# Gated linear attention with a feed-forward layer: another order of SyncE's requests and VectorE's work, and three weight slabs asked for by ScalarE

### What is the reference?

```python
xn = layernorm(x)
q, k = elu(xn @ Wq) + 1, elu(xn @ Wk) + 1
v = xn @ Wv
a = sigmoid(xn @ Wa + ba + 2)
# for each head and token:
S = a * S + outer(k, v);  z = a * z + k
attn = (q @ S) / (q . z + 1e-6)
x = x + attn @ Wo
x = x + (layernorm(x) @ CB.T) * (SCB / 127) + bias
```

### What does the change do?

SyncE's step has another order. `load_pair` becomes `load_rows` and `load_columns`: the rows are requested behind the spread of the decays in the odd step, the columns behind the second spread of the decays and ahead of the products. `spread_norm` is cut in two: `store_norm` opens the even step, and the spread comes ahead of the products instead of behind them. On VectorE `x_lo(1)` and `elu_k(1, 0)` swap places and stand ahead of `normalised(0)`. In the first two steps the splits and the statistics move, and the slabs 3, 4 and 5 are requested by ScalarE on its own queue, between its first splits.

```diff
--- before.py
+++ after.py
@@ -367,7 +367,7 @@
             sp.dma_start(wa_raw[:, :, :], Wa.rearrange("(k p) h -> p k h", p=128)).then_inc(small_loaded, 16)
             for c in range(2):
                 sp.dma_start(ba_c[L * c:L * c + H, :], ba.rearrange("(h a) -> h a", a=1)).then_inc(small_loaded, 16)
-            for n, u in enumerate(order):
+            for n, u in enumerate(order[:NU // 2]):
                 for kt in range(KT):
                     sp.dma_start(raw[KT * n + kt], slab(u)[:, kt, :]).then_inc(raw_loaded[n], 16)
             def output_weights():
@@ -456,7 +456,7 @@
                                      pT[L * c:L * c + H, :]).then_inc(decay_stored, 16)
                     sp.wait_ge(decay_stored, p64[1])
 
-                def load_pair():
+                def load_rows():
 
                     for s in range(2):
                         later = row(sp, i + 3 + s)
@@ -464,6 +464,9 @@
                         if not exists(i):
                             sp.wait_ge(xnT_ready[s], 1)
                         sp.dma_start(xt[s][:, :], x_rows[bass.ds(later, C), :]).then_inc(x_loaded[s], 16)
+
+                def load_columns():
+
                     sp.wait_ge(xT_lo_ready[1], pairs[1])
                     sp.wait_ge(z_ready, pairs[1])
                     at = (pair + 2) * DM
@@ -473,41 +476,53 @@
                     sp.dma_start(xT_in[:, :, :], xT_rows[bass.ds(at, DM), :].rearrange("(k p) c -> p k c", p=128))\
                         .then_inc(xT_loaded, 16)
 
+                def store_norm():
+
+                    sp.wait_ge(rstd_ready, pairs[1])
+                    sp.dma_start(norm_rows, moments[:, :, :].rearrange("p s a -> p (s a)")).then_inc(norm_stored, 16)
+
                 def spread_norm():
 
-                    sp.wait_ge(rstd_ready, pairs[1])
+                    sp.wait_ge(norm_stored, p16[0])
                     wait(sp, xT_normal, pairs[-1])
-                    sp.dma_start(norm_rows, moments[:, :, :].rearrange("p s a -> p (s a)")).then_inc(norm_stored, 16)
-                    sp.wait_ge(norm_stored, p16[0])
                     sp.dma_start(bias_b[:, :], norm_rows.rearrange("(q c) m -> q (c m)", q=1).broadcast_to([128, 4 * C]))\
                         .then_inc(norm_loaded, 16)
 
+                gates = b == 1 and exists(i + 1)
+                second = isinstance(i, int) and i == 0
                 if isinstance(i, int) and i == NC - 3:
                     output_weights()
+                if b == 0 and exists(i + 2) and not second:
+                    store_norm()
                 if exists(i):
                     spread_decays(1, this)
                 if b == 0 and exists(i + 1):
                     spread_decays(0, coming)
+                if b == 1 and exists(i + 3):
+                    load_rows()
                 if exists(i - 2):
                     store_rows(1, i - 2, one[-2])
-                if b == 1 and exists(i + 1):
+                if gates:
                     store_decays()
                     if not exists(i):
                         sp.wait_ge(w_lo_ready, KT)
                     spread_decays(0, coming)
-                wait(sp, qs_ready[1], one[-1] if exists(i - 1) else None)
-                wait(sp, qs_ready[0], one[0] if exists(i) else None)
-                wait(sp, pc_ready, one[0] if exists(i) else None)
+                    if exists(i + 3):
+                        load_columns()
+                if b == 0 and exists(i + 2):
+                    if second:
+                        store_norm()
+                    spread_norm()
+                if exists(i - 1):
+                    sp.wait_ge(qs_ready[1], one[-1])
                 if exists(i):
+                    sp.wait_ge(qs_ready[0], one[0])
+                    sp.wait_ge(pc_ready, one[0])
                     spread_products(1, this)
                 if exists(i + 1):
                     spread_products(0, coming)
-                if b == 0 and exists(i + 2):
-                    spread_norm()
                 if exists(i - 1):
                     store_rows(0, i - 1, one[-1])
-                if b == 1 and exists(i + 3):
-                    load_pair()
                 if isinstance(i, int) and i == NC - 2:
                     for r in range(2):
                         sp.wait_ge(attn_stored[r], 64)
@@ -627,10 +642,18 @@
                 for kt in range(KT):
                     act.activation(w_hi[:, order[n], kt, :], raw[KT * n + kt], ACT.Copy).then_inc(w_hi_ready, 1)
 
+            def load_slab(n):
+
+                for kt in range(KT):
+                    act.dma_start(raw[KT * n + kt], slab(order[n])[:, kt, :]).then_inc(raw_loaded[n], 16)
+
             split_hi(0)
+            load_slab(3)
             for s in range(2):
                 first_x_hi(s)
+            load_slab(4)
             split_hi(1)
+            load_slab(5)
 
             def output_weights_hi(h):
                 act.wait_ge(q_unit_ready[2 * h + 1], NC // 2)
@@ -754,10 +777,12 @@
                         split_hi(2)
                         exp_logits()
                     q_parts(0)
+                    if not first:
+                        chunk_decay()
+                    q_parts(1)
                     if first:
                         split_hi(3)
-                    chunk_decay()
-                    q_parts(1)
+                        chunk_decay()
                     copy_v(0)
                 elif b == 1 and exists(i):
                     chunk_decay()
@@ -1024,16 +1049,20 @@
                 if gates and not first:
                     x_lo(0, pairs[1], xT_in[:, :, tokens(0)])
                     decays()
+                if second:
+                    x_stats(x16[1])
+                    dve.wait_ge(stats_ready, pairs[1])
+                    x_moments(pairs[1])
+                    split_lo(4)
+                if exists(i):
+                    if gates:
+                        x_lo(1, pairs[1], xT_in[:, :, tokens(1)])
+                    elu_k(1, 0)
                 if exists(i - 1):
                     normalised(0)
                 if isinstance(i, int) and i == NC - 1:
                     output_weights_lo(1)
-                if second:
-                    split_lo(4)
                 if exists(i):
-                    elu_k(1, 0)
-                    if gates:
-                        x_lo(1, pairs[1], xT_in[:, :, tokens(1)])
                     decay_matrix(1)
                     if second:
                         split_lo(5)
@@ -1045,25 +1074,20 @@
                         split_lo(2)
                         decays()
                     elu_q(0, 0)
-                    if first:
-                        split_lo(3)
                     decay_matrix(0)
                     if normal:
                         x_stats(x16[2])
                         dve.wait_ge(stats_ready, pairs[2])
                         dve.wait_ge(norm_stored, x16[0])
                     elu_q(1, 1)
+                    if first:
+                        split_lo(3)
                     if normal:
                         x_moments(pairs[2])
                 elif exists(i + 1):
                     elu_q(2, 1)
                     decay_matrix(0)
-                    if second:
-                        x_stats(x16[1])
-                        dve.wait_ge(stats_ready, pairs[1])
                     elu_q(3, 0)
-                    if second:
-                        x_moments(pairs[1])
                     elu_k(0, 1)
                 if isinstance(i, int) and i == NC - 3:
                     output_weights_lo(0)
```

### What did one profiled run look like?

One profiled execution on the slowest core, in us unless ns is written; L12 is line 12 of the kernel. 1 busy time (PEld: TensorE's weight loads), 2 busy tenths in 40 slices (PEclk: granted clock), 3 DMA queues, 4 the chain that ended last, 5 costly groups with the idle time before them and its releaser, 6 DMA issues. The chain is left out here.

```text
span 2284.8 us, 71079 instructions
## 1 busy us (share of the span) xinstructions
PE 2097.7 (92%) x28424; PEld 1800.9 (79%) x28424; DVE 1457.7 (64%) x3308; ACT 679.5 (30%) x1288; POOL 307.7 (13%) x367
## 2 busy tenths in 40 slices
PE   6898898899999998899999998999879999999999
PEld 5777787778888887788888887888768888888887
DVE  6566666676666766666667666666655555555554
ACT  4233333333333333333333333333421111111111
POOL 0121111111221111111211111112010000000000
PEclk9999999999999999999999999999989999999999
DMA  5323233333323233223222333233333333333332
GB/s 167 85 81 84 79 94 97 90 84 88 92 79 83 83 92 107 82 86 90 84 81 81 87 94 102 83 88 98 106 120 111 110 112 119 113 115 110 110 111 87
DMA packets 204592, 220.81 MB, mean 97 GB/s; under 512 B 31360, under 2 KB 146560, under 8 KB 204544
## 3 DMA queue, kind: packets, MB, share of 16 engines
q1 hardware_dynamic: 204544, 220.13, 31.6%
HBM read 168.59 MB, written 51.44 MB: 96 GB/s over the span
## 5 line engine op out<-in xcount | busy, mean ns | idle before, releaser
L1188 PE MATMUL G<-w_hi,xT_hi 128*128 128x512 f32 x1024 | 417.9, 408 | 6.0 <-DVE xT_lo L818 4.6
L1188 PE MATMUL G<-w_lo,xT_hi 128*128 128x512 f32 x1024 | 408.1, 399 | 0.0
L1188 PE MATMUL G<-w_hi,xT_lo 128*128 128x512 f32 x1024 | 405.3, 396 | 0.0
L1188 PE MATMUL G<-xT_hi,w_hi 128*128 128x256 f32 x1024 | 292.0, 285 | 28.4 <-DVE xT_lo L818 27.3
L1188 PE MATMUL G<-xT_lo,w_hi 128*128 128x256 f32 x1024 | 289.7, 283 | 0.0
L1188 PE MATMUL G<-xT_hi,w_lo 128*128 128x256 f32 x1024 | 289.7, 283 | 0.0
L682 ACT ACTIVATE relu_t<-G 128x512 f32<-128x512 f32 x256 | 152.7, 596 | 456.7 <-PE G L1188 456.7
L1188 PEld LDWEIGHTS G<-w_hi,xT_hi 128*128 128x128 f32 x1024 | 198.5, 194 | 50.5 <-DVE xT_lo L818 5.0
L1188 PEld LDWEIGHTS G<-w_hi,xT_lo 128*128 128x128 f32 x1024 | 197.3, 193 | 43.7
L1188 PEld LDWEIGHTS G<-xT_hi,w_hi 128*128 128x128 f32 x1024 | 196.1, 191 | 42.3 <-issue 41.1
L1188 PEld LDWEIGHTS G<-w_lo,xT_hi 128*128 128x128 f32 x1024 | 198.7, 194 | 36.9
(11 more groups left out here) (131 smaller groups left out, 3744.9 us busy)
## 6 DMA issues: line engine op xcount, KB each, us to landing
abc<-decay_rows SPq DMA_DIRECT2D x256, 128.0 KB, 3.1
pbc<-product_rows SPq DMA_DIRECT2D x256, 128.0 KB, 3.0
attn_rows<-attn SPq DMA_DIRECT2D x512, 64.0 KB, 2.0
at_rows<-attn_rows SPq DMA_DIRECT2D x64, 512.0 KB, 3.3
xt<-in_x SPq DMA_DIRECT2D x64, 256.0 KB, 2.7
x_in<-in_x SPq DMA_DIRECT2D x64, 256.0 KB, 3.4
out_rows<-xt SPq DMA_DIRECT2D x64, 256.0 KB, 2.0
xT_in<-in_xT SPq DMA_DIRECT2D x31, 512.0 KB, 5.0
```

Source lines behind the costliest of these rows:

```text
L1188: made = nc.tensor.matmul(to, lhs, rhs, start=(n == 0), stop=(n == len(passes) - 1))
```

### How fast was the old version?

| | before |
|---|---|
| median of 3 runs | 2289.2 us (2288.9 to 2291.93) |
| profiled execution, own time | 2286.59 us |
| its span | 2284.8 us |
| mean granted clock of TensorE | 0.96 |
| TensorE busy | 2097.7 us (92%) |
| VectorE busy | 1457.7 us (64%) |
| ScalarE busy | 679.5 us (30%) |
| GpSimd busy | 307.7 us (13%) |
| pbc request, size and time to landing | 128 KB, 3.0 us |
| xt request | 256 KB, 2.7 us |
| xT_in request | 512 KB, 5.0 us |

### What was expected?

The prediction took TensorE, busy 92% of the span, as the bound. It summed 55 (scores' wait), 43 (clock) and 25 (xT_lo) to 123 us, taking 2289.2 to 2166 us, range 2130 to 2220 us.

### Did it help?

Faster: a run takes 4.3% less time than it did.

| | before | changed |
|---|---|---|
| median of 4 runs each | 2290.27 us (2288.9 to 2291.93) | 2192.41 us (2188.77 to 2194.45) |
| ratio, 95% interval | | 0.9571 (0.9554 to 0.9587) |
| span of the profiled execution | 2284.8 us | 2189.5 us |
| TensorE busy | 2097.7 us | 2046.0 us |
| the rest of the span | 187.1 us | 143.5 us |

The change takes 97.9 us off the median, 4.3%. Between the two spans 95.3 us went. Of these 43.6 us were idle time of TensorE and 51.7 us busy time, with the same 28424 matmuls in both. The clock accounts for nearly all of the busy time that went. An estimate: for each microsecond of the span, TensorE's busy time is multiplied by the share of the clock that was missing in it, and the products are added up; they come to 70.6 us before and 22.5 us after, 48.1 us less.

A forecast was written before the change was run, and what follows sets the result against it.

The forecast's parts named there:

- The late rows hold the scores, and an earlier request frees them.: Odd step: SyncE requests rows xt last, VectorE stands 4.71 us for them; requested before the stores, statistics wait for nothing.
- The wait is paid for twice, through the clock: 1.4 us in each of 30 pairs, 43 us.: Scores after the qT wait: 2.85 us of work at clock 0.50 takes half without the long wait, saving 43 us.
- The columns in front of pbc make it about 1 us later.: SyncE's requests: the 512 KB load of xT_in now stands before pbc, estimated to make pbc about 1 us later.
- So the scores start near 1064.7 and most of the wait goes: about 55 of 70.5 us.: Scores' wait for qT: ScalarE's work after pbc takes some 3 us, then scores start; about 55 of 70.5 us saved.
- The wait for xT_lo goes and gives 25 us.: TensorE's wait for xT_lo: making xT_lo before elu and normalisation on VectorE saves 25 of 31.8 us.
- The state's wait stays.: TensorE's wait for the state update, 35.5 us, was left as it is, with no gain counted.
- The start counts for nothing.: Kernel start: slab requests over two queues and moved first splits change it a few us either way; nothing counted.

### Why was the prediction right, and where it failed?

The main cause of the measured 97.9 us is that SyncE asks for the rows xt early in the odd step instead of last. With this request alone put into the kernel before, it took 2167.7 us in place of 2293.5; with this request alone taken out of the change, a single run took 2295.3 us, as much as before.

- **The late rows hold the scores, and an earlier request frees them.** Right. VectorE waited 4.7 us for the rows in a pair and no longer waits for them, and the scores' wait for qT is gone.
- **The wait is paid for twice, through the clock: 1.4 us in each of 30 pairs, 43 us.** Right in kind and a little small. In the pair that was read TensorE ran at 0.50 behind 2.73 us of idleness; in a pair of the changed kernel it runs at 1.00 behind 1.64 us, and the block of score matmuls went from 1.99 to 1.16 us. TensorE's busy time fell by 51.7 us in all, 48 us of it by the clock (an estimate from its busy time and clock in each microsecond). That one pair came so near is partly luck: the clock fell in 28 of the 30 pairs, in 16 of them for about twice as long as in the one that was read, and in the changed kernel it still falls in 5. The clock rises although most of the wait is left, so this gain did not need the whole wait gone.
- **The columns in front of pbc make it about 1 us later.** Right in size: with the columns put back behind the products ScalarE waited 4.54 us for pbc in a pair and not 5.45. Of these 0.9 us 0.7 is that SyncE asks for pbc later, behind the request for the columns, and 0.2 that pbc takes longer to be read. But the prediction weighed it too lightly: with the scores at 1064.7 and TensorE free at 1064.3 it left 0.4 us of waiting a pair, about 12 us in all. The columns cost 39.9 us: with them back the kernel took 2152.6 us in place of 2192.4, and the scores waited 0.70 us a pair in place of 1.82.
- **"So the scores start near 1064.7 and most of the wait goes: about 55 of 70.5 us."** This is the step that failed. The wait of the scores was 70.5 us over the span before and is 71.8 us after, the longer wait at the start among it; in 1000 us of the middle it went from 46.9 to 38.3 us. It turned from a wait for qT into one for kT. ScalarE copies kT only behind pc, its read of the decay products in pbc, and that read waits for pbc to arrive, so an earlier qT was worth only what stood between the two chains. Moving pc behind the elu parts and the copy of v brought the kernel to 2124.3 us, 68 us less than the change.
- **The wait for xT_lo goes and gives 25 us.** The wait did go, from 31.8 to 3.8 us, but it gave nothing. TensorE arrived at the scores sooner and waited there for kT: with VectorE's old order back it waited 0.93 us for xT_lo and 0.55 us for kT in a pair, with the new order 1.64 us for kT. The kernel with the old order took 2182.9 us, 9.5 us less than the change, most of it in the first 240 us, where the new order's longer waits for kT make the clock fall. The sum had counted two waits on one path as if each stood alone.
- **The state's wait stays.** Right, 35.5 us before and 34.4 us after.
- **The start counts for nothing.** For the slab requests this held: with all six on SyncE's queue the kernel took 2187.95 us, not to be told from the change. The other parts of the start were not measured apart. The change without its early columns is 15 us faster than the early rows alone (ratios 0.9400 and 0.9455). Most of this is won early: the same copy of kT begins at 85.7 us against 91.4, a later one at 231.6 against 240.9, and the last at 1529.3 against 1544.9, so 5.7 and then 9.3 of 15.6 us. Which of the moves in these first pairs does it, the splits, the statistics or the earlier normalisation, stays open.

The sum was 123 us and 97.9 us came, inside the range. That it lies inside is partly luck, because its errors had different signs: the idle time fell by 43.6 us where 55 + 25 = 80 had been counted, and the busy time by 51.7 us where 43 had.

### What carries over to other kernels?

When a late transfer holds an engine, first look at what else the waiting work hangs on, and take the gain as the distance to the next chain, not as the length of the wait; two saved waits on one path that ends at a third wait are not added. In a queue that issues in order, move up only the request that is late: here the large load moved along with it stood in front of a small one that was needed sooner, and took back 40 us. An engine that reads a late arrival in the middle of work which does not need it should read it last; one such read moved was worth 68 us.

### What did the runs show of the hardware that was not expected?

A wait of TensorE for the scores of 1.64 us leaves the granted clock at 1.00, while 2.73, 3.10 and 4.04 us are each followed by a stretch below it (0.50, 0.71 and 0.50). A shorter wait can so give more than its own length: of the 95.3 us between the two spans 43.6 us were idle time. But the length of the one wait does not decide alone. In the kernel before the clock fell behind every wait of 2.18 to 3.10 us for qT, 28 of them, and not behind 1.47 and 1.72 us. In the changed kernel it fell behind 1.93 and 1.95 us, at 763.56 and 1290.42, and stayed at 1.00 behind 2.15, 2.20, 2.27 and even 3.30 us, at 478.62, 861.64, 957.31 and 1530.86.

GpSimd's earlier normalisation falls on other work of VectorE. GpSimd's subtraction of 128x256 took 1003 ns in the mean before and 1234 ns after. A scan of VectorE that begins while GpSimd works took 1.89 us, where one that began just ahead of GpSimd took 1.22 us, as the timelines of VectorE and of GpSimd in the changed kernel show:

```profile
1014.75 1.22 DVE L1026 TENSOR_TENSOR_SCAN D<-abc,eye 128x512 f32<-128x512 f32 x1
...
1019.23 1.89 DVE L1026 TENSOR_TENSOR_SCAN D<-abc,eye 128x512 f32<-128x512 f32 x1
...
1015.16 4.88 POOL L608 TENSOR_TENSOR xT_in<-xT_in,bias_b 128x256 f32<-128x256 f32 x4 [10.00 <-DMA bias_b<-norm_rows]
1020.12 4.58 POOL L612 TENSOR_TENSOR xT_in<-xT_in,bias_b 128x256 f32<-128x256 f32 x4
```

The Trainium skill ("SBUF — State Buffer", Who interferes with whom) says that a VectorE instruction with two inputs in SBUF contends with a GpSimd instruction that reads SBUF; the trace agrees, and the busy time of GpSimd rose from 307.7 to 361.1 us. What this costs in time was not measured.
